# Moving the token-weight product of two mixture-of-experts stages from VectorE to GpSimd

## The diff under test

The second multiplication leaves VectorE's `chunk` and becomes GpSimd's `weigh`. VectorE now waits, before it writes a buffer of `gated`, until GpSimd has read it (`h_ready`). On GpSimd the layernorm of the next batch stands behind `weigh` of chunk 2.

```diff
             def _(pool):
                 st.norm_apply(pool, 0, 0)
-                two_batches(pool, st.NB // 2, lambda b, par: st.norm_apply(pool, b + 1, 1 - par))
+                def weigh(b, k):
+                    n = K * b + k
+                    pool.wait_ge(weight_ready, n + 1)
+                    pool.wait_ge(gated_free, n + 3)
+                    pool.wait_ge(h_free, n + 1)
+                    nc.gpsimd.tensor_tensor(h[:, k % 2, :], gated[:, k % 2, :], weight[:, k % 2, :], ALU.mult)\
+                        .then_inc(h_ready, 1)
+                def body(b, par):
+                    for k in range(2, K):
+                        weigh(b, k)
+                        if k == 2:
+                            st.norm_apply(pool, b + 1, 1 - par)
+                    weigh(b + 1, 0)
+                    weigh(b + 1, 1)
+                weigh(0, 0)
+                weigh(0, 1)
+                two_batches(pool, st.NB // 2, body)
...
-                def chunk(b, k):
+                def chunk(b, k, start=False):
                     n = K * b + k
                     dve.wait_ge(silu_ready, n + 1)
                     dve.wait_ge(u_in_psum, n + 1)
+                    if not start:
+                        dve.wait_ge(h_ready, n - 1)
                     nc.vector.tensor_tensor(gated[:, k % 2, :], silu[:, k % 2, :], u_psum[:, k % 2, :], ALU.mult)\
                         .then_inc(gated_free, 1)
-                    dve.wait_ge(weight_ready, n + 1)
-                    dve.wait_ge(gated_free, n + 3)
-                    dve.wait_ge(h_free, n + 1)
-                    nc.vector.tensor_tensor(h[:, k % 2, :], gated[:, k % 2, :], weight[:, k % 2, :], ALU.mult)\
-                        .then_inc(h_ready, 1)
...
-                chunk(0, 0)
-                chunk(0, 1)
+                chunk(0, 0, start=True)
+                chunk(0, 1, start=True)
```

## The program it belongs to

```python
gates = softmax(xt @ Wg.T); scores, inds = top_k(gates, 2)
scores = scores / sum(scores)
g = einsum('td,ehd->teh', xt, We_gate); u = einsum('td,ehd->teh', xt, We_up)
h = silu(g) * u
y_all = einsum('teh,edh->ted', h, We_down)
y = sum(take(y_all, inds) * scores)
shared = silu(xt @ Ws_gate.T) * (xt @ Ws_up.T) @ Ws_down.T
y = y + sigmoid(xt @ Wsg.T) * shared       # stage: x = x + 0.5 * y, xt = layernorm(x)
```

## The kernel as it stood

| what | value |
|---|---|
| median of 3 runs | 2477.7 us (2471.3 to 2483.0) |
| profiled execution, span | 2473.8 us |
| TensorE matmul busy, whole span | 1779.9 us (72%) |
| VectorE busy, whole span | 1473.9 us (60%) |
| GpSimd busy, whole span | 860.2 us (35%) |
| 1500 to 1700 us (fourth stage): TensorE, VectorE, ScalarE, GpSimd busy | 186.0, 128.2, 97.4, 22.8 us of 200 |
| 2300 to 2400 us (sixth stage): the same | 93.3, 64.2, 48.8, 11.4 us of 100 |
| granted TensorE clock in these two stretches | 1.00 |

### Its profile

The page is one execution under the profiler, slowest core; times in us unless marked ns, Lnnn a source line. Parts: engine busy times, 40 slices in busy tenths (PEclk is TensorE's granted clock), DMA queues, the critical chain, the costliest instruction groups (busy, mean ns, idle before and its releaser), DMA issues. The chain is left out here.

```text
span 2473.8 us, 39683 instructions
## 1 busy us (share of the span) xinstructions
PE 1779.9 (72%) x10236; PEld 979.0 (40%) x10236; DVE 1473.9 (60%) x2831; ACT 975.3 (39%) x2201; POOL 860.2 (35%) x860
## 2 busy tenths in 40 slices
PE   3391489989998998999349089997545454559998
PEld 3281145545554554555338034443212221224443
DVE  4021256656665665666402156664999999956666
ACT  1150146556664665656025044443111111124444
POOL 2404513323332332323230510111867777721110
PEclk9996579999999998999569589998555555569999
DMA  5123642442424334243512300001000000010000
GB/s 164 53 68 83 148 87 54 92 89 45 79 54 80 68 77 79 54 79 66 139 53 66 104 20 17 8 17 51 0 26 13 13 13 13 8 45 17 17 17 13
DMA packets 169333, 135.40 MB, mean 55 GB/s; under 512 B 15281, under 2 KB 162156, under 8 KB 167116
## 3 DMA queue, kind: packets, MB, share of 16 engines
q1 hardware_dynamic: 165080, 125.01, 22.0%
q0 software_dynamic: 4096, 8.40, 1.2%
HBM read 75.13 MB, written 57.41 MB: 54 GB/s over the span
## 5 line engine op out<-in xcount | busy, mean ns | idle before, releaser
L1540 DVE TENSOR_REDUCE s_row_max<-s_s_psum 128x1 f32<-128x384 f32 (+3 forms) x735 | 453.3, 639 | 223.0 <-PE s_s_psum L1345 212.3
L1469 ACT ACTIVATE s_prob<-s_sT_psum 128x512 f32<-128x512 f32 (+3 forms) x1040 | 398.4, 444 | 231.1 <-PE s_sT_psum L1359 223.2
L1343 PE MATMUL s_s_psum<-s_ks,s_qs 96*128 96x128 bf16 (+3 forms) x1070 | 293.5, 307 | 32.1 <-DMA s_ks<-s_stack 13.5
L1357 PE MATMUL s_sT_psum<-s_qs,s_ks 99*128 99x512 bf16 (+3 forms) x1040 | 293.0, 305 | 32.4 <-issue 25.2
L1359 PE MATMUL s_sT_psum<-causal_k,ident 128*128 128x128 bf16 x1040 | 221.3, 221 | 0.0
L1345 PE MATMUL s_s_psum<-causal_q,ident 128*128 128x128 bf16 x1070 | 212.3, 224 | 0.0
L194 POOL TENSOR_TENSOR s_var_eps<-s_mean_var,eps 128x4 f32<-128x4 f32 x37 | 7.4, 200 | 577.3 <-DVE s_mean_var L187 577.3
L1745 POOL TENSOR_TENSOR s_weighted<-s_prob,s_raw 128x2048 f32<-128x2048 f32 x33 | 180.3, 5465 | 66.8 <-ACT s_prob L1811 66.8
L1371 PE MATMUL s_pv_psum<-s_prob,s_va 128*32 128x512 f32 (+3 forms) x2072 | 197.0, 446 | 0.0
L1343 PEld LDWEIGHTS s_s_psum<-s_ks,s_qs 96*128 96x128 bf16 x1070 | 104.8, 99 | 193.7 <-issue 162.3
L743 PE MATMUL s_u_psum<-s_xT,s_w_up 128*128 128x512 f32 x328 | 170.6, 602 | 3.2 <-DVE s_gated L919 3.2
(11 more groups left out here) (201 smaller groups left out, 3374.1 us busy)
## 6 DMA issues: line engine op xcount, KB each, us to landing
s_stack<-s_parts SPq DMA_DIRECT2D x80, 192.0 KB, 2.8
s_qs<-s_stack SPq DMA_DIRECT2D x40, 384.0 KB, 9.5
s_ks<-s_stack SPq DMA_DIRECT2D x40, 384.0 KB, 10.9
s_stack<-s_parts SPq DMA_DIRECT2D x80, 128.0 KB, 2.8
s_x_in<-x_after SPq DMA_DIRECT2D x38, 256.0 KB, 2.9
s_w<-in_L_ffn_w SPq DMA_DIRECT2D x32, 256.0 KB
x_after<-s_x_out SPq DMA_DIRECT2D x24, 256.0 KB, 3.1
s_xs<-sorted_x SPq DMA_DIRECT2D x46, 128.0 KB, 2.1
```

Of the source, the lines that this page charges most:

```text
L1343: last = mm(out, qs[0:ROWS, par, c, pair, hp, qt * P:(qt + 1) * P], ks[0:ROWS, par, c, pair, 0:W], start=True, stop=True)
L1357: last = mm(out, ks[0:ROWS + 3, par, c, pair, kt * P:(kt + 1) * P], qs[0:ROWS + 3, par, c, pair, hp, q0:T], start=True, stop=True)
L1469: nc.scalar.activation(prob[:, (4 * kt + i) % 8, q0:T], sT_psum[:, i, q0:T], ACT.Exp, scale=SCALE)\
L1540: nc.vector.tensor_reduce(row_max[:, g % 2, 4 * qt + heads[0]:4 * qt + heads[-1] + 1], scores, AX.X, ALU.max)\
```

## Expected

TensorE was taken to set the pace in both stages. A cost of 1.65 us less a gain of 1.08 us gave +0.57 us per batch, +9 us over 16 batches, so 2487 us; expected range 2473 to 2502 us.

## Timing with the edit

New time over old: 1.0036, so close to no change.

| | before | after |
|---|---|---|
| median of 7 runs | 2476.6 us (2471.3 to 2483.0) | 2484.0 us (2480.2 to 2493.6) |
| ratio | | 1.0036, 95% interval 1.0019 to 1.0053 |
| span of the profiled execution | 2473.8 us | 2485.3 us |

The ratio is +8.9 us of 2476.6, the difference of the medians +7.4 us and that of the two spans +11.5 us. So the change is a small loss, clear of the measurement, with the interval reaching from +4.7 to +13.1 us.

The account below looks back on a forecast made before the run.

Parts of the forecast that it names:

- The prediction's frame: Both stages: TensorE sets the pace at 2.80 us a round; the move costs once and gains once per batch.
- The cost, a later `x_hat`: GpSimd weighs chunk 2 before the layernorm, which begins 1.65 us later per batch, all of it on TensorE.
- its price: GpSimd's product of one chunk: 1.04 us, taken from the subtraction of the same size.
- The gain: Round with the turn of the weight parts: 1.08 us of delay by VectorE's late expert choice should go.
- The sum: Both stages: 1.65 - 1.08 = +0.57 us per batch, +9 us over 16 batches, 2487 us.
- The prediction's rival: GpSimd's product stretched to about 1.3 us, 0.5 us back: 1.4 us lost per batch, 2500 us; chance 0.4 for over 0.5% slower.
- The 0.5 us: In the rival, only the plain idle time at the weight parts comes back, 0.5 us per batch.

## Review

### Why the prediction was right

The main cause of the outcome: in GpSimd's order the product of chunk 2 stands ahead of the next batch's layernorm, and TensorE was already waiting for that layernorm's result, `x_hat`. On average over the 14 turns of `x_hat` that wait at all, this wait went from 0.97 to 2.17 us. This is shown, not argued: with that one product of ten put back on VectorE the kernel took 2463.2 us, 0.5% faster than before, where with all ten on GpSimd it is 0.36% slower. With that product alone on GpSimd it took 2518.4 us, 1.6% slower; there the granted TensorE clock also fell in ten of 14 rounds, so this loss is larger than the product's share of the loss in the changed kernel.

- The prediction's frame was that TensorE sets the pace, and that the move costs and gains something at one place in each batch. That is right: TensorE's other rounds hide GpSimd's slower product. Nine products on GpSimd, at 1.27 us each against 0.69 us on VectorE at best, cost nothing that can be seen, and the three products between the steps of the choice of experts (chunks 5, 6, 7) alone on GpSimd give the whole gain: 2464.7 us.
- The cost, a later `x_hat`, forecast as 1.65 us for each of 16 batches: the mechanism is right, the terms are not. The layernorm begins later by 1.83 us (1.91 us after the statistics, 0.08 before), because the product takes 1.27 us and not 1.04. The prediction had read its price from a subtraction of the same size, whose second input, however, is one number repeated over 128 columns. But the layernorm itself became shorter, 3.40 us from its first instruction to its last against 3.96, where VectorE's products no longer run beside it; the prediction left that out. TensorE's round grew by 1.18 us on average in 11 batches and by more in three, so in 14 and not 16, for the first turn of each stage waits for nothing.
- Left out entirely: in three of the 14 rounds the granted clock behind the longer wait was near the lower level (0.57 in the one read), where it was 1.00 in all of them before, and these three grew by 2.89 us. That makes the cost 21.6 us in all in the rounds of the trace, 5 us of it from the clock.
- The gain, in the round in which TensorE turns the weight parts, forecast as 1.08 us a batch: the wait for the parts did vanish in every batch, but 0.75 us came back. The prediction counted as delay by VectorE all that this round takes beyond a plain round (2.80 us) and the turn's busy time (0.42 us). Without any wait for VectorE it still takes 3.55 us, so 0.33 us of the 1.08 was never such a delay.
- The sum: forecast 26.4 - 17.3 = +9 us, measured in the rounds 21.6 - 12.0 = +9.6 us, and +8.9 us by the ratio. Both terms were too large by about 5 us. That the total came out so near is luck: the two errors cancel, and 5 us of the measured cost came from the clock, which the prediction did not have.
- The prediction's rival, a clear loss at 2500 us, had GpSimd's product stretched to 1.3 us by VectorE working beside it, with only 0.5 us a batch coming back. The price came true without the stretch: all 164 products take 1.26 to 1.28 us, and with chunk 2's product alone on GpSimd, beside a VectorE that makes the other nine, it takes 1.27 us too. The 0.5 us was too little.

Reversing the order on GpSimd is no way out: with the layernorm first, TensorE waits 2.49 us for the product of chunk 2, which its own order needs just before `x_hat`, and the kernel took 2491.1 us.

### What to carry to other kernels

Before work moves to an idle engine, look for the one piece of that engine's old work that another engine waits for, and where in its queue the new work would stand; a share of 35% busy says nothing of that. A move need not be all or nothing: here three of ten products hold all the gain, one holds all the loss, and the other six together change nothing that can be seen. A longer wait of TensorE can cost more than its length, since the work behind it may run at the lower clock.

### What was unexpected of the hardware

GpSimd and VectorE stretch each other, but only in certain pairs. GpSimd's groups before and after, 1500 to 1700 us:

```profile
L199 POOL TENSOR_TENSOR s_rstd<-s_var_eps,minus_half 128x4 f32<-128x4 f32 x6 | 8.0, 1334 | 0.5
L202 POOL TENSOR_TENSOR s_x_hat<-s_x_centred,s_rstd 128x512 f32<-128x512 f32 x6 | 7.7, 1278 | 0.5
```

```profile
L196 POOL TENSOR_TENSOR s_x_centred<-s_x_in,s_mean_var 128x512 f32<-128x512 f32 x6 | 6.3, 1046 | 0.0
L202 POOL TENSOR_TENSOR s_x_hat<-s_x_centred,s_rstd 128x512 f32<-128x512 f32 x6 | 6.2, 1039 | 0.5
L199 POOL TENSOR_TENSOR s_rstd<-s_var_eps,minus_half 128x4 f32<-128x4 f32 x6 | 6.0, 1006 | 0.5
```

With no product on VectorE beside them, `x_hat` falls from 1.28 to 1.04 us and `rstd` from 1.33 to 1.01. With chunk 2's product alone back on VectorE, `rstd` was 1.33 again and `x_hat` stayed at 1.04. In the other direction, VectorE after, while GpSimd's product ran from 1567.78 to 1569.05:

```profile
1567.62 0.22 DVE L910 SCALAR_TENSOR_TENSOR s_gates_rest<-s_first,s_gates 128x64 f32<-128x64 f32 x1
1567.87 0.22 DVE L877 TENSOR_REDUCE s_next_best<-s_gates_rest 128x4 f32<-128x64 f32 x1
1568.12 1.01 DVE L878 TENSOR_TENSOR s_at_max<-s_gates_rest,s_next_best 128x64 f32<-128x64 f32 x1
1569.17 0.23 DVE L879 TENSOR_TENSOR s_ranked<-s_at_max,rank 128x64 f32<-128x64 f32 x1
```

The comparison of 64 columns (`s_at_max`), 0.22 us in the kernel before, lasts until GpSimd's product is over; the reduction with one input just before it, beside the same product, does not. `gated`, with one input in PSUM, keeps its time too (0.686 us on average against 0.682). The Trainium skill, "SBUF — State Buffer", section "Who interferes with whom", says that a VectorE instruction with two SBUF inputs contends with a GpSimd instruction that reads SBUF, that the lock is exclusive, and that the order of issue decides who is held. The trace agrees for the comparison, which begins 0.34 us after GpSimd's product and ends 0.08 us after it in all 16 batches. For GpSimd's own rows it agrees in direction only: before the change VectorE's product ran on for 0.38 us after `x_hat` had begun, and `x_hat` was 0.24 us longer, not 0.38. The stretched comparison cost no time here: the parts still came before TensorE was free.

The clock is not explained by the length of the wait alone. After the change, rounds with waits of 2.23 and 2.30 us for `x_hat` ran at the lower level, and others with waits of 2.25 and 2.30 us did not. With chunk 2 alone on GpSimd it was 10 rounds of 14, at waits of 2.6 to 2.9 us, and the other four had waited 2.6 to 2.7 us. What else decides it stays open; no run isolated it.
